# Six PSUM banks handed out in turns instead of five for logits and one shared, with the attention steps moved

**Trace summary.** How to read it: one execution, slowest core, us unless ns; L and a number is a source line. 1 busy time by engine, 2 the same in 40 slices (tenths; PEclk the granted TensorE clock), 3 DMA queues, 4 the chain that set the end, 5 groups by cost and what they waited for, 6 DMA issues and landing times.

```text
span 6771.3 us, 142514 instructions
## 1 busy us (share of the span) xinstructions
PE 6277.2 (93%) x46762; PEld 4717.3 (70%) x46762; DVE 5938.4 (88%) x14880; ACT 5481.6 (81%) x16513; POOL 2712.6 (40%) x5536
## 2 busy tenths in 40 slices
PE   6999999999999999999999999999999999999997
PEld 4776667777676776677667767767766777677674
DVE  5889989988998989898898988889888988988895
ACT  4888888888888888888888888888888888888883
POOL 3344344444434444443443444344344434434442
PEclk9799999999999999999999999999999999999999
DMA  5555555555555555555555555555555555555550
GB/s 152 161 165 162 160 168 163 160 165 164 163 162 166 162 160 165 170 163 159 166 163 159 165 167 162 159 167 163 159 164 169 164 161 161 165 160 164 167 162 19
DMA packets 394236, 1078.59 MB, mean 159 GB/s; under 512 B 64371, under 2 KB 338202, under 8 KB 338203
## 3 DMA queue, kind: packets, MB, share of 16 engines
q1 hardware_dynamic: 393499, 1069.47, 50.1%
HBM read 947.68 MB, written 121.53 MB: 158 GB/s over the span
## 4 chain that ended last, share of the span: by engine, by line
PE 54%; ACT 30%; DVE 13%; issue 2%; SPq 1%; POOL 0%; DMA 0%; DVEq 0%; POOLq 0%
ACT onehot L475 25%; PE psum L985 18%; PE psum L339 17%; DVE negmx L425 7%; PE psum L351 6%; PE psum L819 4%; ACT expx L801 2%; PE psum L837 1%; PE psum L836 1%; PE psum L820 1%; DVE mixb L1003 1%; PE psum L835 1%; DVE mixa L1003 1%; PE psum L878 1%; DVE onehot L429 1%
## 5 line engine op out<-in xcount | busy, mean ns | idle before, releaser
L475 ACT ACTIVATE onehot<-psum,negmx 128x196 bf16<-128x196 f32 x14592 | 5089.1, 504 | 756.6 <-DVE negmx L425 736.0
L425 DVE TENSOR_REDUCE negmx<-psum 128x2 f32<-128x392 f32 (+1 forms) x8320 | 4305.0, 554 | 202.0 <-PE psum L339 179.3
L339 PE MATMUL psum<-wK,patches 128*128 128x196 f32 x16384 | 3545.4, 329 | 314.5 <-ACT onehot L475 266.1
L339 PEld LDWEIGHTS psum<-wK,patches 128*128 128x128 f32 x16384 | 2511.0, 203 | 1084.1 <-ACT onehot L475 658.3
L985 PE MATMUL psum<-wff,xT 128*98 128x384 f32 x4096 | 1623.3, 521 | 15.7 <-DVE mixb L1003 8.0
L1010 POOL TENSOR_TENSOR outb<-mixa,mixb 98x192 f32<-98x192 f32 x256 | 151.7, 592 | 2145.0 <-DVE mixb L1003 1417.3
L351 PE MATMUL psum<-onehot,fs 128*32 128x196 bf16 x16384 | 963.7, 313 | 0.9 <-ACT onehot L475 0.9
L985 PEld LDWEIGHTS psum<-wff,xT 128*98 128x98 f32 x4096 | 651.0, 176 | 430.6 <-issue 360.9
L351 PEld LDWEIGHTS psum<-onehot,fs 128*32 128x32 bf16 x16384 | 630.1, 204 | 211.2 <-issue 63.3
L293 POOL TENSOR_TENSOR feat<-xt,feat 128x384 f32<-128x384 f32 x128 | 140.5, 1098 | 1041.8 <-ACT feat L461 1041.7
L429 DVE SCALAR_TENSOR_TENSOR onehot<-psum,negmx 128x392 bf16<-128x392 f32 x896 | 513.3, 573 | 0.0
(11 more groups left out here) (161 smaller groups left out, 5868.7 us busy)
## 6 DMA issues: line engine op xcount, KB each, us to landing
patches<-planes_pad SPq DMA_DIRECT2D x4608, 195.0 KB
planes_pad<-xs SPq DMA_DIRECT2D x256, 390.0 KB, 6.2
xin<-in_x SPq DMA_DIRECT2D x128, 192.0 KB, 4.6
out<-outb SPq DMA_DIRECT2D x128, 147.0 KB
wff<-in_expert_wT SPq DMA_DIRECT2D x2, 576.0 KB
wqk<-in_Wq SPq DMA_DIRECT2D x1, 192.0 KB
wqk<-in_Wk SPq DMA_DIRECT2D x1, 192.0 KB
wv<-in_Wv SPq DMA_DIRECT2D x1, 192.0 KB
```

The lines of the kernel that those rows point to most:

```text
L339: mm = pe.matmul(logits[k % SLOTS][:, t * S:(t + 1) * S], patches[:, s, row:row + W], wK[:, :], start=True, stop=True, skip_group_check=True)
L425: dve.tensor_reduce(negmx[:, ring(b, k), 0:m], src, AX.X, ALU.max, negate=True).then_inc(max_ready, 1)
L475: hot = act.activation(onehot[:, ring(b, k), t], logits[k % SLOTS][:, t * S:(t + 1) * S], ACT.Exp, bias=negmx[:, ring(b, k), t:t + 1])
```

**Timings so far.**

| what | value |
|---|---|
| time, median of 3 runs | 6762.54 us (6762.19 to 6762.9) |
| the profiled execution's own time | 6773.03 us |
| its span | 6771.3 us |
| TensorE busy (matmul) | 6277.2 us, 93% |
| VectorE busy | 5938.4 us, 88% |
| ScalarE busy | 5481.6 us, 81% |
| GpSimd busy | 2712.6 us, 40% |
| mean granted TensorE clock | 0.939 |
| chain that ended last | PE 54%, ACT 30%, DVE 13%, issue 2%, SPq 1% |

**Task.**

```python
# tokenizer, per image
logits = conv3x3(img, conv_w) + conv_b                # 196 channels at 128 x 128 pixels
labels = argmax(logits, over channels)                # the segment of each pixel
score  = sum_c(img * score_w)                         # in the mask of its segment
attn   = softmax over all pixels of (mask * score)    # for each of 196 segments
pooled = sum over the segment's pixels of img * attn
h      = (pooled @ embed_w + embed_b) * present       # 196 tokens x 192
# attention: linear, causal, 4 heads of 64, gated
x = layernorm(h)
q, k, v = elu(x @ Wq) + 1, elu(x @ Wk) + 1, x @ Wv
out = sum_(j<=i) (q_i . k_j) v_j / sum_(j<=i) (q_i . k_j)
h = h + (out @ Wo) * sigmoid(x @ Wg)
# mixture: 8 experts of 192 x 192, the best two of each token
x = layernorm(h)
probs = softmax(x @ router_w.T + router_b)
h = h + weighted mean of the two best experts' (x @ expert_w.T + expert_b)
```

**Patch.** The six banks that held the logits and F become one rotation of six. `bank_turns` lists all their users in the order in which TensorE writes them (65 logits, transposed image, totals, row of maxima, router and eight expert products to a round), and user number n takes bank n modulo 6. Before TensorE writes a user's bank, `wait_bank` waits for the reader of the user six turns earlier. TensorE makes all these users six steps ahead of step k in place of five for the logits alone; the sums over the onehots (`pe_lump`) and the attention work stay in step k. The waits that kept the users of F apart are gone. The tables of the three engines have other steps: the router's exponential comes at ScalarE's step 16 instead of 27 and its second VectorE part at 21 instead of 28 (the first at 14 instead of 26), `h` on TensorE at 35 instead of 32 beside the second gated product on VectorE at 37 instead of 35, the scores on TensorE and ScalarE are five steps apart.

```diff
@@ -38,9 +38,8 @@
 GROUPS = [2] * (W // 2 - 1) + [1, 1]
 STARTS = [sum(GROUPS[:k]) for k in range(len(GROUPS))]
 NG = len(GROUPS)
-SLOTS = 5
+SLOTS = 6
 RING = 13
-assert NG % SLOTS == 0
 
 
 def ring(b, k):
@@ -52,11 +51,39 @@
 BY_DVE = (5, 12, 30, 42, 47, 49, 50)
 BATCH = 5
 assert RING >= BATCH + SLOTS
-PE_AT = dict(t2=0, t3=2, xt=4, t1=6, total=8, qk=(12, 16), top=17, router=21, out=(24, 30), h=32, scores=(35, 39, 42, 45),
-             sums=(53, 54, 55, 56), experts=(24, 29, 34, 38, 43, 48, 53, 58), prep=(12, 23, 34))
-ACT_AT = dict(ct2=2, xt=5, xt_in=7, ct1=10, router=27, elu=(14, 19), gate=(27, 32), e=30, scores=(38, 41, 45, 49))
-DVE_AT = dict(copy=4, keep=12, pmax=14, negm=21, router1=26, router2=28, elu=(18, 24), gated=(30, 35), h1=37,
-              aggregate=42, y=61, mix=(29, 30, 33, 34, 39, 40, 43, 44, 48, 49, 53, 54, 58, 59, 62, 63), prep=(8, 16, 28, 40))
+BANK_AT = dict(xt=3, total=11, router=13, top=18, experts=(24, 29, 34, 39, 44, 49, 54, 59), prep=(18, 34))
+PE_AT = dict(t2=0, t3=2, t1=6, qk=(12, 16), out=(24, 30), h=35, scores=(38, 42, 46, 50), sums=(57, 58, 59, 60), prep=10)
+ACT_AT = dict(ct2=2, xt_in=4, xt=5, ct1=10, router=16, elu=(14, 19), gate=(28, 34), e=27, scores=(43, 47, 51, 55))
+DVE_AT = dict(copy=4, keep=12, pmax=12, router1=14, router2=21, negm=19, elu=(18, 24), gated=(31, 37), h1=40,
+              aggregate=44, y=63, mix=(25, 26, 30, 31, 35, 36, 40, 41, 45, 46, 50, 51, 55, 56, 60, 61), prep=(8, 14, 20, 36))
+
+
+def bank_turns(B):
+
+    turns = {}
+
+    def take(*user):
+        turns[user] = len(turns)
+
+    take("xt", 0)
+    take("top", 0)
+    for r in range(B + 4):
+        for k in range(NG):
+            if r < B:
+                take("logits", r, k)
+            if r + 1 < B and k == BANK_AT["xt"]:
+                take("xt", r + 1)
+            if 1 <= r <= B and k == BANK_AT["total"]:
+                take("total", r - 1)
+            if r >= 4 and k == BANK_AT["router"]:
+                take("router", r - 4)
+            if r + 1 < B and k == BANK_AT["top"]:
+                take("top", r + 1)
+            if r >= 4 and k in BANK_AT["experts"]:
+                take("experts", r - 4, BANK_AT["experts"].index(k))
+            if r == 0 and k in BANK_AT["prep"]:
+                take("prep", 1 + BANK_AT["prep"].index(k))
+    return turns
 
 
 def constants():
...
@@ -327,16 +351,13 @@
 
     def pe_logits(pe, b, par, k):
 
-        if k >= SLOTS:
-            wait_hot(pe, b, k - SLOTS)
-        else:
-            wait_hot(pe, b - 1, k - SLOTS + NG)
+        out = bank("logits", b, k)
         for t in range(GROUPS[k]):
             h = STARTS[k] + t
             s, row = h // BH, h % BH * PW
             if row == 0:
                 pe.wait_ge(patches_in[s], (b + 1) * (16 * TAPS))
-            mm = pe.matmul(logits[k % SLOTS][:, t * S:(t + 1) * S], patches[:, s, row:row + W], wK[:, :],
+            mm = pe.matmul(out[:, t * S:(t + 1) * S], patches[:, s, row:row + W], wK[:, :],
                            start=True, stop=True, skip_group_check=True)
         mm.then_inc(logits_ready, 1)
 
...
 
-    def pe_top(pe, b, par, kept):
+    def pe_top(pe, b, par):
 
         pe.wait_ge(pmax_ready, b + 1)
-        need(pe, tot_copied, 2 * kept)
-        pe.matmul(tot[:, 0:P], pmax[:, par:par + 1].to_broadcast([P, P]), identf[:, :], start=True, stop=True).then_inc(top_row, 1)
-
-    def pe_group(pe, i, par, k, more):
-
-        b = 2 * i + par
-        if k + LAG < NG:
-            pe_logits(pe, b, par, k + LAG)
-        elif more:
-            pe_logits(pe, b + 1, 1 - par, k + LAG - NG)
+        pe.matmul(bank("top", b)[:, 0:P], pmax[:, par:par + 1].to_broadcast([P, P]), identf[:, :], start=True, stop=True).then_inc(top_row, 1)
+
+    def pe_lump(pe, b, par, k):
+
         if k % BATCH == BATCH - 1 or k == NG - 1:
             for j in range(k - k % BATCH, k + 1):
...
-    def pe_router(pe, b, par, kept):
+    def pe_router(pe, b, par):
         wait(pe, "xt_ready", b + 1)
-        wait(pe, "mixed", 16 * b)
-        wait(pe, "tot_copied", 2 * kept)
+        F = bank("router", b)
         for c in range(2):
             for kc in range(2):
                 mm = pe.matmul(F[0:SC, EXPERTS * c:EXPERTS * (c + 1)], rows_of(xT, par, kc, c), wrt[:, kc],
...
@@ -978,9 +992,7 @@
     def pe_experts(pe, b, par, n):
 
         c, pair = n // 4, n % 4
-        wait(pe, "mixed", 16 * b + 2 * n)
-        if n == 0:
-            wait(pe, "rd_ready", b + 1)
+        F = bank("experts", b, n)
         for kc in range(2):
             mm = pe.matmul(F[0:SC, 0:2 * DIM], rows_of(xT, par, kc, c), wff[:, kc, 2 * DIM * pair:2 * DIM * (pair + 1)],
                            start=(kc == 0), stop=(kc == 1))
@@ -994,7 +1006,7 @@
             wait(dve, "w_ready", b + 1)
             wait(dve, "out_ready", 2 * b - 2)
         e, mix = 2 * pair + r, (mixa, mixb)[r]
-        y, w = F[0:SC, DIM * r:DIM * (r + 1)], wt[:, par, c, e:e + 1]
+        y, w = bank("experts", b, n)[0:SC, DIM * r:DIM * (r + 1)], wt[:, par, c, e:e + 1]
         if pair:
             wait(dve, "mixed", 16 * b + 2 * n - 1 + r)
...
         pad_d = nc.dram_tensor("planes_pad", [2, PLANES, (H + 2) * PW + 60], F32).ap()
+        turns = bank_turns(B)
+        users = {n: user for user, n in turns.items()}
+
+        def bank(*user):
+            return psum[:, turns[user] % SLOTS]
+
         g = segment_sums(nc, ctx, a["x"], a["conv_w108"], a["conv_b"], a["score_w"], a["keep"], a["sel"], a["ident"],
-                                           pad_d, psum, psum[:, SLOTS + 2])
-        t = layer(nc, ctx, B, a, out_d, a["ident"], a["tri"], psum, g)
+                                           pad_d, psum, bank, psum[:, SLOTS])
...
+        def wait_bank(pe, *user):
+
+            if turns[user] < SLOTS:
+                return
+            last = users[turns[user] - SLOTS]
+            if last[0] == "logits":
+                g["wait_hot"](pe, last[1], last[2])
+            if last[0] == "xt":
+                pe.wait_ge(g["xt_copied"], last[1] + 1)
+            if last[0] == "total":
+                pe.wait_ge(g["tot_copied"], 2 * last[1] + 2)
+            if last[0] == "top":
+                pe.wait_ge(g["negm_ready"], last[1] + 1)
+            if last[0] == "router":
+                pe.wait_ge(t["r_steps"], last[1] * t["n_rsteps"] + 2)
+            if last[0] == "experts":
+                pe.wait_ge(t["mixed"], 16 * last[1] + 2 * last[2] + 2)
+            if last == ("prep", 1):
+                pe.wait_ge(t["prep_copied"], 4)
+            if last == ("prep", 2):
+                pe.wait_ge(t["prep_steps"], 3)
+
+        def pe_ahead(pe, r, k):
+
+            if r < B:
+                wait_bank(pe, "logits", r, k)
+                g["pe_logits"](pe, r, r % 2, k)
+            if r + 1 < B and k == BANK_AT["xt"]:
+                wait_bank(pe, "xt", r + 1)
+                g["pe_xt"](pe, r + 1, (r + 1) % 2)
+            if 1 <= r <= B and k == BANK_AT["total"]:
+                wait_bank(pe, "total", r - 1)
+                g["pe_total"](pe, r - 1, (r - 1) % 2)
+            if r >= 4 and k == BANK_AT["router"]:
+                wait_bank(pe, "router", r - 4)
+                t["pe_router"](pe, r - 4, r % 2)
+            if r + 1 < B and k == BANK_AT["top"]:
+                wait_bank(pe, "top", r + 1)
+                g["pe_top"](pe, r + 1, (r + 1) % 2)
+            if r >= 4 and k in BANK_AT["experts"]:
+                n = BANK_AT["experts"].index(k)
+                wait_bank(pe, "experts", r - 4, n)
+                t["pe_experts"](pe, r - 4, r % 2, n)
+            if r == 0 and k in BANK_AT["prep"]:
+                n = 1 + BANK_AT["prep"].index(k)
+                wait_bank(pe, "prep", n)
+                t["pe_prep"](pe, n)
+
+        LAG = SLOTS
+
         def pe_round(pe, i, par, r, does, more, more2):
             b = 2 * i + par
-            kept = b if r is None else min(r, B)
+            if r == 0:
+                for k in range(LAG):
+                    pe_ahead(pe, 0, k)
             if r == 2:
                 pe.wait_ge(t["mats_ready"], 7)
             for k in range(NG):
+                if k + LAG < NG:
+                    pe_ahead(pe, r, k + LAG)
+                elif r + 1 < B + 4:
+                    pe_ahead(pe, r + 1, k + LAG - NG)
                 if does[0]:
-                    g["pe_group"](pe, i, par, k, more)
-                if r == 0 and k in PE_AT["prep"]:
-                    t["pe_prep"](pe, PE_AT["prep"].index(k))
+                    g["pe_lump"](pe, b, par, k)
+                if r == 0 and k == PE_AT["prep"]:
+                    t["pe_prep"](pe, 0)
                 if does[3] and k == PE_AT["t2"]:
                     t["pe_t2"](pe, b - 3, 1 - par)
                 if does[4] and k == PE_AT["t3"]:
                     t["pe_t3"](pe, b - 4)
-                if more and k == PE_AT["xt"]:
-                    need(pe, t["mixed"], 16 * (b - 4))
-                    need(pe, g["negm_ready"], b + 1)
```

(71 more changed lines are left out.)

**Outcome.** Slower: a run takes 17.5% more time than it did.

The changed kernel takes 7951.3 us (median of 4, 7926.55 to 7956.96) against 6762.36 us: ratio 1.1752, 95% interval 1.1727 to 1.1776. It is 17.5% slower where a gain of 2.5% was forecast. The profiled execution took 7951.18 us with a span of 7949.4 us.

What follows compares the result with a forecast made beforehand. The prediction took TensorE to set the pace, idle only 7% of the span. Gains of 132 us (gated product) and 65 us (onehots) less 30 us of new waits gave 167 us, to 6595 us, between 6450 and 6730.

Steps and rivals of the forecast that it cites:

- TensorE's wait for the gated product (132 us): Experts' stretch, ahead of h: PE stands 1.03 us once a round, 131.9 us in all; all 132 us counted as gained.
- the router's stop on VectorE: VectorE waits 234.6 us for the router's exponential, making gating late; five ScalarE steps between router parts should remove it.
- a quarter (65 us) of TensorE's 266 us of waits for onehots: In about a third of each round PE waits for onehots to leave five banks; a deeper rotation outside experts saves 65 us.
- the charge of 30 us for all new waits: Totals, router and expert banks return after three or four logits, scores may wait for ScalarE's copy; 30 us charged.
- its strongest way to the other side: VectorE's shared-bank users (totals, maxima, mixes) hold up logits: 460 us lost against 200 gained, 7020 us; no chance given.
- no matmul is removed: On TensorE, the prediction's only word on matmul work: none is removed, so the sum has no term for it.

**Why the prediction was wrong.**

**The measured cause.** The change makes TensorE issue its logits one step further ahead (step k + 6 in step k instead of k + 5), while the attention work stays in step k, and the tables of VectorE and ScalarE were not set to that. In-order engines then stand for each other, above all in three places: TensorE's expert products for VectorE's mixes, which add up the experts' outputs (355 us over the span), VectorE ahead of y, the division of the attention's two sums, for those sums (259 us), and ScalarE ahead of the exponentials of q and k and of a copy (311 and 141 us). TensorE's clock falls as well: 3657 us at half clock in place of 826, and of the 1178 us by which the span grew, 949 are busy time of the same matmuls. Taking the stops away one after the other, with the rotation and all its work kept, gave 7951 us, then 7133 us (both mixes in one step, first in it), 6928 us (the four sums in one step and y a step later), and 6607 us (the parts of q, k and two copies moved by a step or two on the three engines). The last is 2.5% below the kernel before. So six banks in turns did not cost the 17.5% by themselves; the places of the consumers did, in the rotation and outside it: the new attention steps alone, in the kernel before with its five banks, took 7155 us, and the rotation alone, with the old attention steps, 7746 us.

**How a stop comes about: count the lead.** Work that TensorE does in its step p stands in its queue behind logits p + 6. A consumer in step c of another engine therefore stands until TensorE is p + 6 - c logits ahead of it. For the first exponential, 12 + 6 - 14 = 4 (3 before, with 10 us of waiting); for the copy 0 + 6 - 2 = 4 (3 before, 16 us); for y 60 + 6 - 63 = 3 (56 + 5 - 61 = 0 before, 2 us), one of which is the sixth bank's and two the moved steps'. The other way round, an expert product behind logits 29 takes the bank of the product before it, because five logits and one product are just six turns; it waits until VectorE has done the mix in its step 26, so VectorE may be at most three logits behind there (four before: logits 34 against step 30). TensorE has to be three ahead for y and must not be more than three ahead for the mixes. The longest such wait is where a step holds more: the timeline of the changed kernel, PE and then DVE (start, us, instruction, idle before it):

```profile
3556.22 0.90 PE L360 MATMUL psum<-wK,patches 128*128 128x196 f32 x6
3559.06 1.53 PE L997 MATMUL psum<-wff,xT 128*98 128x384 f32 x4 [1.95 <-DVE mixb L1015]
...
3556.55 0.56 DVE L907 SCALAR_TENSOR_TENSOR h<-gated,psum 98x384 f32<-98x384 f32 x1 [0.57 <-PE psum L881]
3557.14 0.62 DVE L912 BATCH_NORM_STATS2 bns<-h 98x6 f32<-98x192 f32 x2
3557.79 0.42 DVE L1015 SCALAR_TENSOR_TENSOR mixa<-psum,wt,mixa 98x192 f32<-98x192 f32 x1
3558.13 0.56 DVE L438 TENSOR_REDUCE negmx<-psum 128x2 f32<-128x392 f32 x1
3558.60 0.41 DVE L1015 SCALAR_TENSOR_TENSOR mixb<-psum,wt,mixb 98x192 f32<-98x192 f32 x1
```

VectorE has the sum h (L907), two statistics, two mixes and a maximum to do before TensorE may write the next product: 1.95 us of stop, once a round.

**Step by step.** That TensorE's wait for the gated product (132 us) would go was right: it is gone. That the router's stop on VectorE would go was right too: 234.6 us became 0.6 (the prediction counted five steps between the router's two VectorE parts; the tables give seven, 14 to 21). That a quarter (65 us) of TensorE's 266 us of waits for onehots would be saved was wrong in the change, where they are 313 us. With the stops removed they are 136.5 us, 130 less than before; how much of that the deeper rotation gives was not separated. The step that failed first is the charge of 30 us for all new waits: TensorE's waits for mixes by themselves are 355 us, and the charge had only TensorE's waits in it, so that 710 us of stops on VectorE and ScalarE were left out. The prediction named waits on the shared banks as its strongest way to the other side, and put 7020 us on it. That way was right in part: it had the logits wait for the mixes, where in the change the logits do not and the expert products do (the 8 us that it cited from before were the experts' too). It had 460 us of such waits, more than the 355 measured; its time fell short because it priced a wait at its own length.

**What the sum did not have at all: the clock.** It said no more than that no matmul is removed, so PE's busy time was taken as given. Busy time grew by 949 us with the same 46762 matmuls. The smallest change that shows it is the kernel before with the sums four steps later and y two: VectorE's wait ahead of y went from 2 to 151 us and the time rose by 336 us (4.95%), with half clock from 826 us to 2244 (2 x (1 - 0.842) x 7102). That is about twice the length of the wait, and none of it is longer idle time of TensorE, which fell from 494 to 455 us. (The move also leaves no expert product behind the last sums, so not all of it need be the stop's.) The stretch of the kernel before that shows the fall, 0.79 behind a part in which PE waited a little at each step, was in the trace and was not priced.

On this point the Trainium skill, "TensorE: Matmul & The Clock Gate", section "A second HAM failure mode: psum-queue depth-cycling", describes for a bf16 kernel micro-idles of TensorE between groups of matmuls as PSUM banks are cycled, with a clock that swings between its two levels. The shorter low stretches of the changed kernel agree: TensorE stood 1.95 us for a mix and 10 us at 0.50 followed. The long ones, of 24 us, agree only in part, as TensorE had not stood in the 5 us before 78 of 126 of them.

**What stays open.** Why the clock falls behind the four attention sums is not settled. In the kernel before, expert products come between the sums and behind them, and the clock stays at 1.00 there in nearly all rounds; in the change all eight experts run ahead of the sums, and VectorE stands for the sums at the same time. Stops go with it: in the kernel before with nothing but the sums and y later, one expert product was still among the sums, TensorE stood some 1 us ahead of nearly every long stretch, and the clock was low behind the sums. But a stop of TensorE is not needed. The fastest kernel keeps all eight experts ahead of the sums and has no wait of TensorE for a mix; its clock is 0.870, against 0.939 before, and in one of its rounds TensorE is busy for all of the 6.90 us ahead of the fall and all of the 17.10 us at 0.50 behind it. About half of its 1723 us at half clock is of that kind. So the order of the work, all experts ahead of the sums, remains as a rival for that part of the loss. With the last three experts moved back among and behind the sums the kernel took 8110 us, but with the stops still there (419 us ahead of y); no kernel had the stops gone and experts among the sums. Nor was it separated how much of the 819 us from the early mixes is the 355 us of waits and how much the clock; only that PE was busy 483 us less (7226.4 to 6743.6) and idle 336 us less.

**What to carry to other kernels.**

When one engine's work is issued a step further ahead, count again for each consumer how many units ahead the producer must be and for each buffer how many it may be; the two bounds must leave room, and distances in a static table have to be reset on every engine at once. Set the period at which a shared user recurs against the number of banks: a product every five logits in a rotation of six lands on its own bank each time. Look at the granted clock before and after: when the same matmuls take longer, price a new stop of TensorE, or of the engine that frees its banks, well above its own length, and look at what TensorE did ahead of the fall, since it need not have stood.

**What the runs showed of the hardware that was not expected.**

The busy share of a stretch does not tell its clock. The part without experts ran at 1.00 before the change, with PE busy 4.40 of 5.15 us in one of its slices; in the changed kernel it ran at 0.50 for 23.8 us with PE busy 21.77 us (the same matmuls also last longer at 0.50: 2.77 us for 1.45).

The clock fell behind short stops: a stop of TensorE of 1.95 us for a mix was followed by 10 us at 0.50. In the kernel before with the sums and y later, TensorE had stood 0.9 us or more in the 5 us before 87 of the 89 stretches of over 12 us at half clock, which last some 20 us. And it fell with no stop at all: in the fastest kernel it went from 1.00 to 0.50 behind the attention sums, with TensorE busy 6.90 of the 6.90 us before and 17.10 of the 17.10 us at 0.50.
